# A graph layer's far tile: one whole tile in 24 groups by ScalarE's single-row loads, or half a tile in every 12

### Which function is being tuned?

```python
Q, K, V = x @ Wq + bq, x @ Wk + bk, x @ Wv + bv          # [6250, 96]
E = edge_attr @ We + be                                  # [206250, 96]
score = K[src] * Q[dst] / sqrt(12) * E                   # per edge
score = exp(clip(score.reshape(-1, 8, 12).sum(-1, keepdims=True), -5, 5))
wV = segment_sum(V[src] * score, dst);  Z = segment_sum(score, dst)
out = layernorm(x + (wV / (Z + 1e-6)).reshape(6250, 96))
```

### Which lines change?

The loop's body is twelve groups, run 30 times. In the last group of each twelve (31 times, the unrolled one after the loop included) the fourth tile is split: GpSimd gathers its partitions 0 to 63, ScalarE loads rows for partitions 64 to 127 into a buffer `far` one body ahead and copies them into the group's `kv` buffer. `kv_far` is gone, and every tile has a gather of GpSimd. Beside it: a piece is 96 x 2 nodes (95 x 2 before) and the rest 106 x 1 (85 x 2 before), the updates of the window ids move ahead of the last sums, the second of the two last stores is issued by ScalarE, and SyncE loads twelve window starts at once.

```diff
-BODY = 2 * KV_SLOTS
-BODIES = LOOP_END // 2
-KV_SLOT_GROUPS[KV_SLOTS - 1] = len(range(KV_SLOTS - 1, GROUPS, BODY))
+POOL_FIRST = X_GROUPS + KV_SLOTS
+FAR_SLOT = KV_SLOTS - 1
-ACT_ROWS = [6 if 2 <= k < BODY - 1 else 2 if k == 1 else 0 for k in range(BODY)]
+FARS = LOOP_END - LOOP_START + 1
+FAR_FIRST = P // 2
+ACT_ROWS = [5, 6, 6, 6, 6, 6, 2, 5, 6, 6, 5, 5]
+ACT_CHUNKS = [range(0, 3), range(3, 6), range(6, 9), range(9, 12)]
-PIECE_PARTITIONS = 95
+PIECE_PARTITIONS = 96
-REST_PARTITIONS = (NODES - PIECES * PIECE) // PIECE_TILES
-REST_HEAD = 80
+REST_PARTITIONS = NODES - PIECES * PIECE
+REST_HEAD = 96
...
-        kv_far = sb("kv_far", [P, GROUP_TILES, 2 * DIM])
+        far = sb("far", [P, 2 * DIM])
...
-            for g in range(first, BODY):
-                step(g // KV_SLOTS, g % KV_SLOTS, None)
-            with eng.Fori(1, BODIES) as body:
-                body_of[eng] = body
-                for half in range(2):
-                    for u in range(KV_SLOTS):
-                        step(2 * body + half, u, half)
+            for g in range(first, KV_SLOTS * LOOP_START):
+                step(g // KV_SLOTS, g % KV_SLOTS)
+            with eng.Fori(LOOP_START, LOOP_END) as i:
+                for u in range(KV_SLOTS):
+                    step(i, u)
...
@@ gpsimd @@
-                def gather(g, tiles, buffer, gathered):
+                def gather(s, partitions):
                     pool.wait_ge(idx_ready, group_count)
                     pool.reg_add(group_count, group_count, 1)
-                    for j in range(tiles):
+                    for j in range(GROUP_TILES):
+                        n = partitions if j == FAR_TILE else P
                         nc.gpsimd.indirect_dma_start(
-                            out=buffer[:, j, :], out_offset=None, in_=kv_table,
-                            in_offset=bass.IndirectOffsetOnAxis(ap=idx[g % KV_SLOTS][:, j:j + 1], axis=0),
-                        ).then_inc(gathered, 16)
+                            out=kv[s][0:n, j, :], out_offset=None, in_=kv_table,
+                            in_offset=bass.IndirectOffsetOnAxis(ap=idx[s][0:n, j:j + 1], axis=0),
+                        ).then_inc(kv_ready[s], 16)
...
+                def gather_group(i, s):
+                    if not isinstance(i, int) or KV_SLOTS * i + s >= POOL_FIRST:
+                        pool.wait_ge(msg_ready, p * GROUPS + KV_SLOTS * i + (s - KV_SLOTS + 1))
+                    gather(s, FAR_FIRST if s == FAR_SLOT and has_far(i) else P)
@@ vector @@
+                        if kv_of(i, u) is kv[u]:
+                            dve.wait_ge(kv_ready[u], 64 * kv_uses(i, u))
+                            if u == FAR_SLOT and has_far(i):
+                                dve.wait_ge(far_copied, fars_done(p, i, 1))
...
-                dve.wait_ge(acc_done, p * GROUPS + GROUPS)
-                nc.vector.tensor_scalar(window_ids[:, :], ...)
-                nc.vector.tensor_scalar(start_f[0:1, :], ...)
-                dve.wait_ge(window_step, p * 3 + (steps[0] + 2))
-                nc.vector.tensor_copy(start_i[0:1, :], start_f[0:1, :]).then_inc(window_step, 1)
@@ scalar @@
+                def copy_far(i):
+                    act.wait_ge(far_rows_act, 16 * sum(ACT_ROWS) * fars_done(p, i))
+                    act.wait_ge(msg_ready, done(p, i, 0, -1))
+                    nc.scalar.copy(kv[FAR_SLOT][FAR_FIRST:P, FAR_TILE, :], far[FAR_FIRST:P, :]).then_inc(far_copied, 1)
+                def far_rows(i, u):
+                    of = i + 1
+                    ...
+                    for chunk in ACT_CHUNKS:
+                        if chunk[0] == u:
+                            indices[:] = load_indices(act, P * (of - LOOP_START) + (FAR_FIRST + sum(ACT_ROWS[:u])),
+                                                      sum(ACT_ROWS[j] for j in chunk))
+                    if u == 0:
+                        act.wait_ge(far_copied, fars_done(p, of))
+                    for row in range(sum(ACT_ROWS[:u]), sum(ACT_ROWS[:u + 1])):
+                        load_row(act, FAR_FIRST + row, indices.pop(0), far_rows_act)
...
-                    if half is not None:
-                        for to, row in load_rows(act, ACT_ROWS, p, i, u, half):
-                            act.dma_start(to, row).then_inc(far_rows_act, 16)
+                    if u == 0 and has_far(i):
+                        copy_far(i)
+                    far_rows(i, u)
```

More of the change, by code:

```diff
@@ L54 @@
 SCALE = HEAD_DIM ** -0.5
-assert LOOP_START == 2 and LOOP_END % 2 == 0 and sum(ACT_ROWS) == P
+assert FAR_FIRST + sum(ACT_ROWS) == P
 assert TILES % GROUP_TILES == 0 and NODES % NODE_TILES == 0 and LAST_WINDOW + WINDOW <= NODES_PAD
-assert PIECES * PIECE + REST_PARTITIONS * PIECE_TILES == NODES and PIECES == GROUPS // KV_SLOTS - 1
+assert PIECES * PIECE + REST_PARTITIONS == NODES and PIECES == GROUPS // KV_SLOTS - 1
 def gnn_resnorm(nc, x_tiles, x_nodes, edge_tiles, src, far_src, dst, first_dst, weights, out):
@@ L145, in gnn_resnorm, with node_buffers @@
         q_rest = acc_all[:, 0:NODE_TILES * DIM].rearrange("p (t d) -> p t d", d=DIM)
[L148 to L161, removed]
+        def node_buffers(tag, n, tiles):
+            return {"x_res": sb(f"x_res{tag}", [n, tiles * DIM]),
+                    "z": sb(f"z{tag}", [n, tiles, HEADS]),
+                    "rz": sb(f"rz{tag}", [n, tiles, HEADS]),
+                    "attn": sb(f"attn{tag}", [n, tiles * DIM]),
+                    "y": sb(f"y{tag}", [n, tiles * DIM]),
+                    "stats": sb(f"stats{tag}", [n, tiles, 6]),
+                    "mean_var": sb(f"mean_var{tag}", [n, tiles, 2]),
+                    "std": sb(f"std{tag}", [n, tiles]),
+                    "rstd": sb(f"rstd{tag}", [n, tiles]),
+                    "normed": sb(f"normed{tag}", [n, tiles * DIM])}
+        piece_buffers = node_buffers("", PIECE_PARTITIONS, PIECE_TILES)
+        rest_buffers = node_buffers("_rest", REST_PARTITIONS, 1)
         piece_acc = sb("piece_acc", [MSG, PIECE_TILES, PIECE_PARTITIONS])
@@ L273, in slot_uses @@
             return p * SLOT_GROUPS[slot(u, k)] + i * (KV_SLOTS // SLOTS) + ((u + k) // SLOTS + 1)
[L275 to L312, removed]
+        def kv_uses(i, u):
+            return i + (1 if u >= X_GROUPS else 0)
+        def has_far(i):
+            return not isinstance(i, int) or LOOP_START <= i <= LOOP_END
+        def fars_done(p, i, k=0):
+            return p * FARS + i + (k - LOOP_START + 1)
@@ L313, in load_rows, with load_indices @@
+        def load_indices(eng, first, count):
             _, values = nc.values_load_multi_w_load_instructions(
-                far_src_sb[0:1, bass.ds(P * body + (first - P), rows[k])], engines=[eng.engine],
+                far_src_sb[0:1, first:first + count] if isinstance(first, int)
+                else far_src_sb[0:1, bass.ds(first, count)], engines=[eng.engine],
                 min_val=0, max_val=NODES - 1,
                 skip_runtime_bounds_check_because="an index of a node, as those that GpSimd gathers by")
[L317 to L320, removed]
@@ L322, in gnn_resnorm @@
-        body_of = {}
-        def all_groups(eng, step, first, last):
-            for g in range(first, BODY):
-                step(g // KV_SLOTS, g % KV_SLOTS, None)
-            with eng.Fori(1, BODIES) as body:
-                body_of[eng] = body
-                for half in range(2):
-                    for u in range(KV_SLOTS):
-                        step(2 * body + half, u, half)
-            for g in range(BODY * BODIES, last + 1):
-                step(g // KV_SLOTS, g % KV_SLOTS, None)
+            return list(values)
@@ new lines, in load_row, with kv_of @@
+        def load_row(eng, row, value, landed):
+            eng.dma_start(far[row:row + 1, :].rearrange("p (a b) -> p a b", a=2),
+                          kv_table[bass.ds(value, 1), :].rearrange("p (a b) -> p a b", a=2)).then_inc(landed, 16)
+        def kv_of(i, u, k=0):
+            return x_kv[u + k] if isinstance(i, int) and 0 <= KV_SLOTS * i + u + k < X_GROUPS else kv[(u + k) % KV_SLOTS]
+        def all_groups(eng, step, first, last):
+            for g in range(first, KV_SLOTS * LOOP_START):
[3 more added lines that the diff above has]
+                    step(i, u)
+            for g in range(KV_SLOTS * LOOP_END, last + 1):
+                step(g // KV_SLOTS, g % KV_SLOTS)
@@ L414, in store_piece, with step @@
                                  ).then_inc(out_written, 16)
-                def step(i, u, half):
+                starts = {}
+                def step(i, u):
                     if has_piece(i) and u == 0:
@@ L437, in step @@
                                  ).then_inc(edge_ready[s], 16)
-                    start = sp.value_load(start_i[0:1, bass.ds(g, 1)], min_val=0, max_val=LAST_WINDOW)
+                    if isinstance(i, int):
+                        start = sp.value_load(start_i[0:1, bass.ds(g, 1)], min_val=0, max_val=LAST_WINDOW)
+                    else:
```

(123 more changed lines are left out.)

21 lines of the change are left out of this document (10 added, 11 removed).

### Where does the old version spend its time?

One profiled execution on the slowest core, in us unless ns is written; L12 is line 12 of the kernel. 1 busy time (PEld: TensorE's weight loads), 2 busy tenths in 40 slices (PEclk: granted clock), 3 DMA queues, 4 the chain that ended last, 5 costly groups with the idle time before them and its releaser, 6 DMA issues.

```text
span 2049.4 us, 47971 instructions
## 1 busy us (share of the span) xinstructions
PE 1776.2 (87%) x8326; PEld 1564.1 (76%) x8326; DVE 1193.6 (58%) x3301; ACT 428.9 (21%) x1773; POOL 1534.1 (75%) x1606
## 2 busy tenths in 40 slices
PE   7599989898988989798898989888798988979896
PEld 5489878787877778687787878777687877778785
DVE  5666656565655556465565556555555655555565
ACT  3311222222222122122212222221222221122222
POOL 6677777777777777777777777777777777777775
PEclk8855555555555555555555555555555555555555
DMA  6655545455554545454454445444454544545442
GB/s 212 186 158 144 147 136 145 135 146 138 141 138 132 140 136 142 130 140 135 134 140 132 140 135 141 135 134 137 133 143 133 140 136 134 138 134 142 136 138 80
DMA packets 214112, 286.62 MB, mean 140 GB/s; under 512 B 60764, under 2 KB 145783, under 8 KB 213800
## 3 DMA queue, kind: packets, MB, share of 16 engines
q0 software_dynamic: 76144, 155.52, 27.9%
q1 hardware_dynamic: 133816, 126.95, 21.6%
q10 hardware_dynamic: 3840, 1.48, 0.3%
HBM read 272.71 MB, written 11.00 MB: 138 GB/s over the span
## 4 chain that ended last, share of the span: by engine, by line
POOL 41%; issue 21%; ACTq 12%; PE 9%; DMA 6%; DVE 5%; ACT 3%; DVEq 1%; SPq 1%; POOLq 1%
POOL kv L494 39%; ACTq L885 8%; DMA kv<-kv_table,idx 5%; ACTq L313 4%; PE banks L971 3%; PE banks L1001 2%; PE banks L989 2%; DVE score L745 1%; POOL kv_far L494 1%; PE banks L909 1%; DVE prod L715 1%; DVEq L736 1%; ACT L851 1%; DVE msg L696 1%; DMA kv_far<-kv_table 1%
## 5 line engine op out<-in xcount | busy, mean ns | idle before, releaser
L494 POOL DMA_INDIRECT kv<-kv_table,idx x1516 | 1454.8, 960 | 474.1 <-issue 445.7
L971 PE MATMUL banks<-w_all,edge 97*128 97x96 f32 x3224 | 797.2, 428 | 133.6 <-DVE prod L730 125.1
L971 PEld LDWEIGHTS banks<-w_all,edge 97*128 97x128 f32 x3224 | 722.9, 329 | 150.2 <-issue 73.9
L1001 PEld LDWEIGHTS banks<-hot,msg 128*104 128x104 f32 x3224 | 645.1, 291 | 137.3 <-issue 127.6
L1001 PE MATMUL banks<-hot,msg 128*104 128x32 f32 x3224 | 595.3, 349 | 38.5 <-issue 28.4
L989 PE MATMUL banks<-q_diag,hot_t 128*128 128x384 bf16 x1209 | 465.6, 523 | 3.3 <-DMA q_diag<-q_table 1.6
L866 ACT CAST hot_t<-banks 128x128 bf16<-128x128 f32 x403 | 107.3, 266 | 1348.5 <-issue 890.3
L715 DVE TENSOR_TENSOR prod<-kv,banks 128x384 f32<-128x384 f32 x379 | 207.0, 546 | 283.0 <-DMA kv<-kv_table,idx 280.7
L696 DVE TENSOR_TENSOR msg<-kv,msg 128x384 f32<-128x384 f32 x379 | 210.9, 556 | 130.7 <-ACT msg L877 127.2
L730 DVE TENSOR_TENSOR prod<-prod,banks 128x384 f32<-128x384 f32 x403 | 221.6, 550 | 10.6
L989 PEld LDWEIGHTS banks<-q_diag,hot_t 128*128 128x128 bf16 x1209 | 158.9, 147 | 81.4 <-issue 73.3
(11 more groups left out here) (92 smaller groups left out, 441.6 us busy)
## 6 DMA issues: line engine op xcount, KB each, us to landing
edge<-in_edge_tiles SPq DMA_DIRECT2D x403, 192.0 KB
kv_far<-kv_table ACTq DMA_DIRECT2D x1920, 0.8 KB
q_diag<-q_table SPq DMA_DIRECT2D x1612, 18.0 KB
kv<-kv_table,idx POOLq DMA_INDIRECT x1516
kv_table<-kv_stage SPq DMA_DIRECT2D x10, 480.0 KB, 3.8
q_table<-q_parts SPq DMA_DIRECT2D x10, 360.0 KB, 2.6
x_buf<-in_x_tiles SPq DMA_DIRECT2D x10, 240.0 KB, 3.7
x_res<-in_x_nodes SPq DMA_DIRECT2D x32, 71.2 KB
```

The costliest lines, as they stand in the source:

```text
L494: nc.gpsimd.indirect_dma_start(out=buffer[:, j, :], out_offset=None, in_=kv_table, in_offset=bass.IndirectOffsetOnAxis(ap=idx[g % KV_SLOTS ...
L971: last = nc.tensor.matmul(e_ps[b1][:, j * DIM:(j + 1) * DIM], edge[s1][:, j * TILE:(j + 1) * TILE], w_edge, start=True, stop=True)
L1001: last = nc.tensor.matmul(sum_ps[b1], msg[b1][:, j, :], hot[slot(u, -1)][:, j, :], start=(j == 0), stop=(j == GROUP_TILES - 1))
```

### How long did it take before?

| | |
|---|---|
| time, median of 3 (lowest to highest) | 2048.05 us (2047.6 to 2049.48) |
| profiled execution | 2051.29 us |
| its span | 2049.4 us |
| TensorE busy (granted clock) | 1776.2 us, 87% (0.52) |
| GpSimd busy | 1534.1 us, 75%, 1606 instructions |
| VectorE busy | 1193.6 us, 58% |
| ScalarE busy | 428.9 us, 21% |
| chain of waits, by engine | POOL 41%, issue 21%, ACTq 12%, PE 9%, DMA 6%, DVE 5% |
| DMA, mean rate | 140 GB/s |

### What was expected?

The prediction took GpSimd's issuing of gathers, 1.265 us each, to bound the kernel. It summed 2048.05 + 19.0 (15 more gathers) - 10.9 (half gathers) - 2.0 (tail) = 2054.2 us, said 2054 us, range 2047 to 2064 us.

### What happened to the run time?

New time over old: 1.0049, so close to no change.

| | before | after |
|---|---|---|
| time, median (lowest to highest), 6 runs each | 2046.28 us (2042.7 to 2049.48) | 2055.17 us (2053.0 to 2058.14) |
| ratio to before, 95% interval | | 1.0049 [1.0037, 1.0062] |
| span of the profiled execution | 2049.4 us | 2056.3 us |
| GpSimd busy, instructions | 1534.1 us, 1606 | 1540.1 us, 1621 |
| packets of instruction fetch (q14) | 298 | 26 |

The account below looks back on a forecast made before the run.

Parts of the forecast that it names:

- GpSimd's issue bounds the loop, and the consumers' stalls are free: Loop: each gather costs GpSimd 1.265 us, it never runs out of free buffers; removing VectorE's far-tile stalls brings nothing.
- 15 more gathers, +19.0 us: GpSimd in the loop: 1580 gathers instead of 1565, 15 x 1.265 = +19.0 us.
- A gather of 64 rows saves 0.35 us, 31 x 0.35 = -10.9 us: Split far tiles: the 0.305 us gap stays, part of the 0.96 us goes by rows; 31 gathers save 10.9 us.
- The tail, -2 us: After the last gather: window updates moved, rest one tile instead of two, last stores from two queues; about 2 us less.
- The sum, 2054.2 us: Whole kernel: 2048.05 + 19.0 - 10.9 - 2.0 = 2054.2 us.
- The other side: Split far tiles: a half gather costs half of all 1.265 us, saving 19.6 us; with the shorter tail 2045.5 us.
- the lower end: Range's 2047 us: a half gather's cost, gap and all, goes in proportion to rows.
- the 2065 us of a half gather that saves nothing: Case behind the range's upper end: a half gather saves almost nothing, about 2065 us.

### Why was the prediction right, and where one step of it was not?

The main cause is the number of gathers that GpSimd issues. The change replaces 1565 gathers, each 0.960 us and a gap of 0.305 us, by 1580, and of the 31 that now take 64 rows each still costs 0.903 us and the same gap. Leaving out just these 31 took the changed kernel from 2062.52 us on one chip to 2027.69 us on another, which is 20.9 us below the kernel before there; 16 gathers fewer and the shorter end come to 22.2 us. The old loop with all its tiles gathered by GpSimd, 15 gathers more and no row loads by ScalarE, was 12.3 us slower than the kernel before.

- **GpSimd's issue bounds the loop, and the consumers' stalls are free**: right. VectorE waited 79.9 us for the far tile before and no longer does; it now waits 457.4 us for gathers in place of 280.7 + 79.9 us, and nothing was gained. With the gathers of the loop cut to 64 rows the time fell by 53.0 us, with no other engine's work changed.
- **15 more gathers, +19.0 us**: right in mechanism, and 15 x 1.265 us fits the 20.9 us by which 16 gathers fewer and the shorter end brought the time below the kernel before. No run adds 15 gathers and nothing else.
- **A gather of 64 rows saves 0.35 us, 31 x 0.35 = -10.9 us**: wrong, and the step that failed. The trace after shows 0.903 us against 0.955 us, so 31 x 0.052 = -1.6 us; by medians in the kernel with 64 rows throughout it is 0.043 us. I had no row for it and took half the rows to be worth a third of a gather; they are worth a twentieth. The Trainium skill bears on this in "DMA: Bandwidth & Descriptors", section "Anatomy of one DMA — SWDGE (gpsimd) path", which calls the cost of generating descriptors small and says "You can emit a lot of descriptors before the incremental cost shows up". The trace agrees in that 64 rows fewer take off 43 to 52 ns; it also shows that the 0.9 us that are left hold the issuing engine for each gather. "Perfetto Trace Analysis" of the Trainium skill, section "DMA Instruction — SWDGE (GPSIMD)", says that such a span ends when the descriptors are made, not when the data has moved; that fits a kernel whose time follows these spans, which halving the bytes shortens by 43 ns.
- **The tail, -2 us**: right, 15.5 to 13.4 us from the start of the last gather to the end. The other traces agree: 15.6 us with the old end, 13.3 to 13.9 us in the five with the new one. Which of the edits to the end gives how much was not tried.
- **The sum, 2054.2 us**: that 2055.17 us came out so near was luck, because other errors stood against the first. The half gathers' saving was 9.3 us too large (10.9 against 1.6 us). With 19.0 - 1.6 - 2.0 the change should have cost 15.4 us. It measured 14.0 us on one chip and 8.9 us by the medians of the six runs. Between the two traces whole gathers shortened by 4.8 ns on average (959.7 to 954.9), 1549 x 4.8 = 7.4 us. Of that 4.6 us is the 3 ns by which the two executions differ already in gathers that the change does not touch. The rest, 2.8 us, is fewer long gathers in that execution; in another of the same changed kernel they were 2.4 us longer in sum. Whether the other runs shared this is not shown, as each kernel has one or two traces. The starting point was off too: I summed from 2048.05 us, where six runs gave 2046.28 us. So 1.8 us of start and 6.5 us by which the medians lie under the 15.4 us hid most of the 9.3 us.
- **The other side (half a gather at half the price, 2045.5 us)**: that needed 0.633 us of saving where 0.05 was there. Its 2045.5 us, named as the case of the lower end, also lay below the range's 2047 us, as the 2065 us of a half gather that saves nothing lay above its 2064 us.

My first account of those 7.4 us was also wrong. The kernel before fetched code all through its loop (298 packets against 26), and I took that to lengthen the gathers. With the changed kernel's loop unrolled to 24 groups 271 packets came back, and the gathers took the same 1509.5 us. What the long gathers share is VectorE's message multiplication: in the changed kernel's second trace all 66 gathers that start with 0.2 to 0.5 us of it still to run take 1.02 us or more, and none of the 172 that start as deep in VectorE's other large instructions takes over 0.96 us.

The division of the far tile does not earn its keep here: with all rows by GpSimd and none by ScalarE the changed kernel took 2056.67 us instead of 2062.52 us. Its half gathers save 1.6 us, while with ScalarE's row loads whole gathers take some 11 us more above 946 ns each (16.2 against 5.0 us). Most of that is 66 gathers that start beside the message multiplication, against 12. No run moved that multiplication alone, so why the row loads bring more gathers beside it stays open. In the kernel before a whole tile went to ScalarE, a whole gather of 1.25 us was saved for 128 row loads, and that does pay: 12.3 us.

### What carries over to other kernels?

Where one engine issues a long row of indirect DMAs, count its instructions before its rows: at sizes like these, 64 and 128 rows, work taken off it pays when an instruction disappears, not when one shrinks. Moving half of each of 31 tiles away costs the helper as much as moving 15 whole ones and saves almost nothing. Where some pieces of a long row take longer than the common length, look at what another engine is doing when they start. Before a few nanoseconds a piece are put down to a change, look at the same instruction in a part of the program that did not change.

### What did the runs show of the hardware?

- An indirect DMA of 64 rows of 768 bytes held GpSimd 0.903 us, one of 128 rows 0.946 us (medians), with 0.305 us between one and the next: about 0.7 ns a row and 0.86 us that does not go with rows (0.903 - 64 x 0.0007, drawn from these two sizes only).
- Gathers of over 1.05 us came 71 times in the changed kernel and 13 times when ScalarE issued no row loads, 1580 gathers in each. They vary: another trace of the changed kernel has 55, and the old loop without row loads has 48.
- A gather that starts with 0.2 to 0.5 us of VectorE's multiplication `msg<-kv,msg` (two inputs from SBUF, where each of the others below has one) still to run is longer in every one of the eight traces: 1.119 us on average for 66 of them in the changed kernel and none under 1.02 us, against 0.945 us and none over 0.96 us for 172 that start as deep in `prod<-kv,banks`, `prod<-prod,banks` or `score<-prod`.
- 271 packets of instruction fetch instead of 26 in one span changed neither the gathers' total nor the time by more than the runs' spread, as long as ScalarE's row loads ran.
